# A graph network's first layer: direction factors behind the matrices, and a running maximum from rows spread by DMA

## The edit

- The first product's direction factors for its 64 scalars, and the y0 and direction factors of the second, are put on after the matrices. `val0` becomes `val0b` and `val0c`, which give four columns blocks (`pP`: one to be multiplied by the three directions, three already vectors); the head matrices become `hd0a`, `hd0b`, `hd0c`. TensorE turns 3 blocks of 128 columns in place of 4, and has 3 matrices for a group and product in place of 4. ScalarE scales the edge's weights and the second product by y0 (`weights_scaled`, `scaled_by_y0`) and spreads 8 head columns over three directions (`spread_over_axes`); VectorE adds them (`axes_added`) and weighs in two instructions. The gated vectors' dot runs on GpSimd over four columns blocks, its cross on VectorE.
- The maximum: TensorE turns the 8 columns of logits once, ScalarE copies them (`rows8`), SyncE stores 4 KB to DRAM, waits, and loads them spread over all 128 partitions (512 KB, `spread`). VectorE adds a mask and takes the maximum in one instruction for each head (`tensor_tensor_reduce` over 256 edges), which takes the old maximum in. Before, ScalarE and VectorE masked each head and group over 128 nodes (`xm`), TensorE turned four blocks, and VectorE reduced them.
- The one-hot of the destinations goes from VectorE (`is_equal`) to ScalarE (`Abs`, then `Relu(1 - x)`).
- The records are 93 columns wide in place of 90, since the directions are held twice and the squared length of a direction is added; GpSimd computes that, and ScalarE writes it into the staged records, in the first stage.

```diff
...
+    def logits_spread(i, u):
+        rows = logit_rows[u % 2]
+        sp.wait_ge(logits_copied.h, logits_copied.done(i, u))
+        sp.sem_inc(sp_tick, 1)
+        sp.dma_start(rows.rearrange("(r e) -> r e", r=8), rows8[0:8, u % 2, :]).then_inc(row_out.h, 16)
+        sp.wait_ge(row_out.h, row_out.done(i, u))
+        sp.sem_inc(sp_tick, 1)
+        sp.wait_ge(top.h, top.free(i, u, 1))
+        sp.sem_inc(sp_tick, 1)
+        every = bass.AP(tensor=rows.tensor, offset=rows.offset, ap=[[0, P], [256, 4], [1, 256]])
+        sp.dma_start(spread, every).then_inc(row_in.h, 16)
     for u in range(4):
         records(0, u, True)
...
+    def gated_dots(i, u):
+        po.wait_ge(gated.h, gated.done(i, u))
+        po.sem_inc(pool_tick, 1)
+        po.wait_ge(tp2_ready.h, tp2_ready.free(i, u, 1))
+        po.sem_inc(pool_tick, 1)
+        dots_pool(L, gated_v, dots2, 6, u % 4).then_inc(pooled2.h, 1)
...
+    def weights_scaled(i, u):
+        ac.wait_ge(w_ready.h, w_ready.done(i, u))
+        for g in range(G):
+            c = slice(224 * g + 64, 224 * g + 160)
+            last = nc.scalar.activation(pW[:, c], pW[:, c], ACT.Copy, scale=rec[:, u % 4, g, 2:3])
+        last.then_inc(w_scaled.h, 1)
...
+    def scaled_by_y0(i, u):
+        ac.wait_ge(vs_ready.h, vs_ready.done(i, u))
+        ac.wait_ge(gated.h, gated.done(i, u))
+        for g in range(G):
+            last = nc.scalar.activation(second[:, g, 128:320], second[:, g, 320:512], ACT.Copy,
+                                        scale=rec[:, u % 4, g, 2:3])
+        last.then_inc(y_scaled.h, 1)
...
+    def mask_turned(i, u):
+        ac.wait_ge(copied.h, copied.done(i, u))
+        ac.wait_ge(top.h, top.free(i, u, 2))
+        nc.scalar.activation(mb[:, u % 2], ohT[:, u % 4], ACT.Copy, bias=-NEG, scale=NEG)\
+            .then_inc(minus_ready.h, 1)
+    def one_hot(i, u):
+        s4 = u % 4
+        ac.wait_ge(rec_in[s4].h, rec_in[s4].at(i * 32 + 32))
+        for g in range(G):
+            last = nc.scalar.activation(apart[:, g, :], iota1[:, :], ACT.Abs, scale=-1.0,
+                                        bias=rec[:, s4, g, 0:1])
+        last.then_inc(turned_down.h, 1)
+        ac.wait_ge(turned_down.h, turned_down.done(i, u))
+        ac.wait_ge(summed.h, summed.free(i, u, 4))
+        nc.scalar.activation(oh[:, s4], apart, ACT.Relu, scale=-1.0, bias=unit[:, 0:1]).then_inc(oh_ready.h, 1)
...
+    def logits_row(i, u):
+        ac.wait_ge(logits_t.h, logits_t.done(i, u))
+        ac.wait_ge(row_out.h, row_out.free(i, u))
+        nc.scalar.activation(rows8[0:8, u % 2, :], pA[0:8, :], ACT.Copy).then_inc(logits_copied.h, 1)
+    def spread_over_axes(i, u):
+        ac.wait_ge(h_ready.h, h_ready.done(i, u))
+        ac.wait_ge(y_held.h, y_held.done(i, u))
+        ac.wait_ge(hw_ready.h, hw_ready.free(i, u))
+        for g in range(G):
+            for k in range(3):
+                last = nc.scalar.activation(qv[:, u % 2, g, :, 8 * k:8 * k + 8], pHv[:, g, :, 41:49],
+                                            ACT.Copy, scale=held_y[:, u % 2, g, k:k + 1])
+        last.then_inc(q_made.h, 1)
...
-    def heads(i, u, g):
+    def heads(i, u, g, end):
         pe.wait_ge(t2c.h, t2c.done(i, u, g + 1))
-        hd = pHv[:, g, :].rearrange("p (h f) -> p h f", h=4)
-        nc.tensor.matmul(hd[:, :, 0:16], mT2[:, g, 0:128], W["svlin0"][:, :], start=True, stop=True)
-        for k in range(3):
-            last = nc.tensor.matmul(hd[:, :, 16 + 8 * k:24 + 8 * k],
-                                    mT2[:, g, 128 * k + 128:128 * k + 256],
-                                    W["vvlin0"][:, :], start=True, stop=True)
-        if g == G - 1:
+        hd = pHv[:, g]
+        nc.tensor.matmul(hd[:, :, 1:49], mT2[:, g, 0:128], W["hd0a"][:, :], start=True, stop=False)
+        nc.tensor.matmul(hd[:, :, 1:33], mT2[:, g, 128:256], W["hd0b"][:, :], start=False, stop=False)
+        last = nc.tensor.matmul(hd[:, :, 33:49], mT2[:, g, 256:384], W["hd0c"][:, :],
+                                start=False, stop=True)
+        if end:
             last.then_inc(h_ready.h, 1)
...
     def logits_turned(i, u):
-        pe.wait_ge(xm_ready.h, xm_ready.done(i, u))
-        pe.wait_ge(top.h, top.free(i, u, 1))
-        for h in range(4):
-            last = nc.tensor.transpose(pX[:, 128 * h:128 * h + 128], xm[:, 1, h, :], ident[:, :])
-        last.then_inc(xm_t.h, 1)
+        pe.wait_ge(leak.h, leak.done(i, u))
+        pe.wait_ge(logits_copied.h, logits_copied.free(i, u, 1))
...
-    def weighed_y0(i, u):
-        w, v, y0 = weights(), vectors(msg[:, u % 2]), y0_of(u)
-        for g in range(G):
-            nc.vector.scalar_tensor_tensor(tp[:, 0, g, 0:64], w[:, g, 0:64], y0[:, g, :],
-                                           msg[:, u % 2, g, 0:64], ALU.mult, ALU.mult)
-            nc.vector.scalar_tensor_tensor(rows(0)[:, g, :, 64:96], v[:, g], y0[:, g, :],
-                                           w[:, g, 128:160].unsqueeze(1).to_broadcast([P, 3, 32]),
-                                           ALU.mult, ALU.mult)
...
+    def scalars_weighed(i, u):
+        ve.wait_ge(msg_ready.h, msg_ready.done(i, u))
+        ve.wait_ge(w_scaled.h, w_scaled.done(i, u))
+        ve.wait_ge(t1.h, t1.free(i, u, 1))
+        nc.vector.tensor_tensor(
+            pair_of_blocks(), weights()[:, :, 0:128].rearrange("p g (j c) -> p g j c", j=2),
+            msg[:, u % 2, :, 0:64].unsqueeze(2).to_broadcast([P, G, 2, 64]), ALU.mult)
...
+    def vectors_weighed(i, u):
+        nc.vector.tensor_tensor(rows(0), vectors(msg[:, u % 2]), axes(weights()[:, :, 128:160]), ALU.mult)
+    def dot_joined(i, u):
+        ve.wait_ge(pooled1.h, pooled1.done(i, u))
+        nc.vector.reduce_sum(t_sum[:, :, :], t_dot.rearrange("p g k c -> p g c k"), AX.X)\
+            .then_inc(joined1.h, 1)
...
     def gates(i, u):
-        nc.vector.tensor_tensor(
-            vsv[:, u % 2, :, 64:160].rearrange("p g (i c) -> p g i c", i=3),
-            pVv[:, :, 160:256].rearrange("p g (i c) -> p g i c", i=3),
-            th2[:, :, 64:96].unsqueeze(2).to_broadcast([P, G, 3, 32]), ALU.mult)\
-            .then_inc(gated.h, 1)
-    def spread(i, u):
-        ve.wait_ge(xm0_ready.h, xm0_ready.done(i, u))
-        ve.wait_ge(leak.h, leak.done(i, u, 3))
-        ve.wait_ge(xm_t.h, xm_t.free(i, u, 1))
-        for h in range(4):
+        ve.wait_ge(gate_step.h, gate_step.done(i, u))
+        ve.wait_ge(t2.h, t2.free(i, u, 1))
+        ve.wait_ge(summed.h, summed.free(i, u, 2))
+        for g in range(G):
             last = nc.vector.scalar_tensor_tensor(
-                xm[:, 1, h, :], mb[:, u % 2, 1, :], a4[:, u % 2, 1, h:h + 1], xm[:, 0, h, :],
-                ALU.add, ALU.max)
-        last.then_inc(xm_ready.h, 1)
-    def highest(i, u):
-        ve.wait_ge(xm_t.h, xm_t.done(i, u))
-        nc.vector.reduce_max(tm[:, :], pX[:, :].rearrange("p (h e) -> p h e", h=4),
-                             AX.X).then_inc(top.h, 1)
+                gated_v[:, g], th[:, u % 2, g, 64:96].unsqueeze(1).to_broadcast([P, 4, 32]), 1.0,
+                pPv[:, g], ALU.add, ALU.mult)
...
+    def gated_cross_plus(i, u):
+        nc.vector.tensor_tensor(t_cr[:, 1, :, 0:2, :], gated_v[:, :, 1:3, :], y_of(u, 2, 4), ALU.mult)
+        nc.vector.tensor_tensor(t_cr[:, 1, :, 2:3, :], gated_v[:, :, 0:1, :], y_of(u, 4, 5),
+                                ALU.mult).then_inc(crossed2.h, 1)
...
+    def gated_dot_halves(i, u):
+        ve.wait_ge(pooled2.h, pooled2.done(i, u))
+        nc.vector.tensor_tensor(halves, dots2[:, :, 0:2], dots2[:, :, 2:4], ALU.add)\
+            .then_inc(joined2.h, 1)
+    def gated_dot(i, u):
+        ve.wait_ge(joined2.h, joined2.done(i, u))
+        nc.vector.tensor_tensor(second[:, :, 0:32], halves[:, :, 0], halves[:, :, 1], ALU.add)
...
-    def raised(i, u):
-        ve.wait_ge(top.h, top.done(i, u))
-        ve.wait_ge(m_step.h, m_step.free(i, u, 1))
+    def raised_by_penalty(i, u):
+        ve.wait_ge(mnew_ready.h, mnew_ready.free(i, u, 1))
         ve.sem_inc(ve_tick, 1)
-        nc.vector.scalar_tensor_tensor(mnew[:, u % 2, :], mnew[:, (u + 1) % 2, :], pair_of(i, u), tm[:, :],
-                                       ALU.add, ALU.max).then_inc(m_step.h, 1)
-    def drop(i, u):
+        nc.vector.tensor_scalar(based[:, :], mnew[:, (u + 1) % 2, :], pair_of(i, u), None, ALU.add)\
+            .then_inc(m_step.h, 1)
+    def highest(i, u):
+        ve.wait_ge(row_in.h, row_in.done(i, u))
+        ve.sem_inc(ve_tick, 1)
+        ve.wait_ge(minus_ready.h, minus_ready.done(i, u))
+        ve.sem_inc(ve_tick, 1)
         ve.wait_ge(m_step.h, m_step.done(i, u))
         ve.sem_inc(ve_tick, 1)
-        nc.vector.scalar_tensor_tensor(mdiff[:, u % 2, :], mnew[:, (u + 1) % 2, :], pair_of(i, u),
-                                       mnew[:, u % 2, :], ALU.add, ALU.subtract)\
+        for h in range(4):
+            last = nc.vector.tensor_tensor_reduce(
```

(183 more changed lines are left out.)

398 lines of the change are left out of this document (191 added, 207 removed).

## The computation

```python
msg_s, msg_v = s_src[src] + s_dst[dst], v_src[src] + v_dst[dst]      # 64 scalars, 32 vectors of 3
w1 = rbf @ W_rbf                                                     # 224 weights of this edge
m1_s = [w_a*msg_s*y0, w_b*dot(msg_v, y1)/sqrt3]                      # 96 scalars
m1_v = [w_c*msg_s (x) y1, w_d*msg_v*y0, w_e*cross(msg_v, y1)/sqrt2]  # 128 vectors; y1 is the edge's direction
a = sum(leaky_relu(m1_s @ W_alpha) * alpha_dot)                      # one logit for each of 4 heads
ex = exp(a - segment_max(a, dst)); alpha = ex / segment_sum(ex, dst)
val_s, val_v = m1_s @ Ws_val, (m1_v @ Wv_val) * sigmoid(val_s @ Wg)
m2_s, m2_v = the same product of sigmoid(val_s), val_v and y, with weights of the layer, not of the edge
h = [m2_s @ Ws_vlin, m2_v @ Wv_vlin]                                 # 4 heads of 16 + 24 columns
agg = segment_sum(alpha * h, dst)
```

## Baseline

| | |
|---|---|
| median of three runs | 10028.24 us |
| the profiled execution, its time | 10025.29 us |
| its span, first to last instruction | 10023.6 us |
| mean granted TensorE clock | 0.939 |
| TensorE busy in matmuls | 8892.0 us (89%) |
| VectorE busy | 8738.0 us (87%) |
| ScalarE busy | 6941.7 us (69%) |
| GpSimd busy | 6578.3 us (66%) |
| DMA | 692.09 MB, mean 69 GB/s |

### One profiled run, no edit

How to read it: one execution, slowest core, us unless ns; L and a number is a source line. 1 busy time by engine, 2 the same in 40 slices (tenths; PEclk the granted TensorE clock), 3 DMA queues, 4 the chain that set the end, 5 groups by cost and what they waited for, 6 DMA issues and landing times. The chain is left out here.

```text
span 10023.6 us, 242037 instructions
## 1 busy us (share of the span) xinstructions
PE 8892.0 (89%) x47028; PEld 6332.3 (63%) x47029; DVE 8738.0 (87%) x31527; ACT 6941.7 (69%) x26312; POOL 6578.3 (66%) x9554
## 2 busy tenths in 40 slices
PE   7664399999999999999998999997899988999997
PEld 3323388888888888888885444446555556444445
DVE  8883299999999999999997999994688877999995
ACT  0002288888888888888875666663699976777774
POOL 4777777777777777777553666661477763666661
PEclk9895599999999999999998999996799999999996
DMA  6333222222222222222113444442233353444443
GB/s 247 106 112 114 60 37 37 37 37 37 38 37 37 37 37 37 37 37 37 22 18 92 95 94 94 95 93 39 57 76 76 76 62 88 94 95 95 95 93 55
DMA packets 1478208, 692.09 MB, mean 69 GB/s; under 512 B 1258638, under 2 KB 1349706, under 8 KB 1477962
## 3 DMA queue, kind: packets, MB, share of 16 engines
q0 software_dynamic: 219136, 411.56, 16.9%
q1 hardware_dynamic: 1245736, 274.26, 14.5%
q10 hardware_dynamic: 13218, 4.99, 0.2%
HBM read 515.04 MB, written 171.77 MB: 69 GB/s over the span
## 5 line engine op out<-in xcount | busy, mean ns | idle before, releaser
L1086 PE MATMUL bank<-tp,oh 128*128 128x480 f32 (+1 forms) x2640 | 1281.3, 567 | 173.1 <-DVE tp L1173 124.3
L994 POOL DMA_INDIRECT shared<-table,vsv x990 | 994.6, 1005 | 535.2 <-DVE tp L1173 173.8
L994 POOL DMA_INDIRECT shared<-table,hw x990 | 990.9, 1001 | 515.9 <-DVE tp L1173 216.2
L1078 PE MATMUL bank<-w_fc,hT 128*128 128x448 f32 (+1 forms) x2640 | 1168.5, 524 | 3.1 <-ACT hT L1012 3.1
L838 POOL DMA_INDIRECT rec_dst<-ACC x784 | 802.6, 1024 | 356.1 <-issue 245.8
L1712 POOL DMA_INDIRECT gat<-table,rec x880 | 887.8, 1009 | 220.5 <-issue 199.1
L1748 ACT ACTIVATE shared<-bank 128x512 f32<-128x512 f32 x1760 | 943.0, 586 | 124.0 <-PE bank L1823 117.3
L1699 POOL DMA_INDIRECT rec_src<-ACC x784 | 838.1, 1069 | 201.9 <-issue 186.0
L1823 PE MATMUL bank<-ident,tp 128*128 128x128 f32 x7040 | 932.7, 276 | 3.0 <-ACT tp L869 2.0
L994 POOL DMA_INDIRECT shared<-table,msg x660 | 660.6, 1001 | 326.4 <-issue 106.5
L1823 PEld LDWEIGHTS bank<-ident,tp 128*128 128x128 f32 x7040 | 830.4, 147 | 3.8 <-ACT tp L869 2.3
(11 more groups left out here) (299 smaller groups left out, 26162.4 us busy)
## 6 DMA issues: line engine op xcount, KB each, us to landing
rec_dst<-tp SPq DMA_DIRECT2D x44, 900.0 KB, 24.1
ACC<-in_attrs SPq DMA_DIRECT2D x56, 637.0 KB, 5.1
rec_src<-tp SPq DMA_DIRECT2D x44, 730.0 KB, 7.5
ACC<-in_attrs SPq DMA_DIRECT2D x196, 130.0 KB
shared<-table,vsv POOLq DMA_INDIRECT x990
shared<-table,hw POOLq DMA_INDIRECT x990
gat<-table,rec POOLq DMA_INDIRECT x880
rec_dst<-ACC POOLq DMA_INDIRECT x784
```

What stands on the lines that cost most here:

```text
L994: nc.gpsimd.indirect_dma_start(out=gatx[:, u % 4, g, 0:L.row], out_offset=None, in_=tables[L.n][:, :], in_offset=IOff(ap=heads[u][:, g, L. ...
L1078: nc.tensor.matmul(pW[u % 2][:, 0:G * WC], hT[:, u % 2, :], fc2[:, :], start=True, stop=True)\
L1086: done = nc.tensor.matmul(pS[u % 4][:, 0:TW], oh[:, u % 4, g, :], products[u % 4][:, g, 64:64 + TW], start=g == 0, stop=g == G - 1)
```

## Measured

The edit cost 0.93% of the run time.

The changed kernel takes 10126.31 us, the median of four runs (10117.03 to 10128.63), against 10030.59 us before in the same comparison: a ratio of 1.0093 (95% interval 1.008 to 1.0106). It is slower by 0.93%. The profiled execution has a span of 10115.1 us against 10023.6.

A forecast was written before the change was run, and what follows sets the result against it. The logits' loop through DRAM, not VectorE's work, was taken to set a step of 9.0 us: 0.2 x 440 = 84 us less, and 10 us more for wider records, gave 9955 us, range 9740 to 10230.

The forecast's parts named there:

- the way to the slower side: Layer 0's logits round trip takes 1 us more than summed, behind record loads: step 9.7 us, 10250 us; slower given 0.36.
- TensorE "has room": In layer 0 TensorE drops 4 of 16 turns, 4 matrices and 3 of 4 logit turns, so has room.
- The loop through DRAM: Logits go to DRAM and back before the next pair's maximum: 9.0 to 9.4 us a step, likeliest 9.0.
- the 84 us of saving: Layer 0's 440 steps each get 0.2 us shorter, at a likeliest step of 9.0 us.
- VectorE's saving: VectorE in layer 0 loses one-hot, masks, reduction and scaled products, gains fused passes: 0.6 us less a step, 8.2 to 8.3.
- ScalarE near 8.2 us: ScalarE saves copy time and masks, takes the one-hot, y0 scalings and six small spreads: about 8.2 us a step.
- The first stage: The wider records were forecast to cost 10 us more.
- If the loop is hidden: Case where the logits' trip through DRAM does not set layer 0's step: 8.6 us a step, 9780 us.

## Afterwards

### Why the prediction was right or wrong

The forecast was 9955 us and faster; the measured time is 10126.31, slower by 0.93%. It lies inside the range given (9740 to 10230), but on the other side, to which a chance of 0.36 was given. That it lies inside is luck and not the working: the way to the slower side that the forecast priced was a round trip 1 us longer than its sum, with a step of 9.7 us, and what came was a step of 9.35 us with a round trip of the forecast size and a lowered clock that no term stood for. Point by point:

- **TensorE "has room": this step failed.** It was reckoned that TensorE drops 4 of 16 turns (transposes), 4 matrices and 3 of 4 turns of the logits, and its room was put at no cost, without a reason. Its busy time in layer 0 did fall, from 974.72 to 868.16 of 1000 us. But it now idles for 1.24 us a step where it was 0.23, in one step 0.57 us before the turn of the logits and 0.65 us before the next inputs, and in 40 of the 127 steps between 2000 and 3200 us there is a stretch of some 3.4 us at half clock (1.2 GHz). Each such step took 9.81 us, the others 9.14. Seven transposes of the identity in each step's gaps, whose result nobody reads, brought the granted clock from 0.94 to 0.99 and the kernel from 1.0093 to 1.0024 of the time before. The Trainium skill, TensorE: Matmul & The Clock Gate, section "A second HAM failure mode: psum-queue depth-cycling", tells of a bf16 kernel in which short idle times between groups of matmuls make the clock swing between its two levels. This fp32 trace agrees, with 0.94 granted where it was 1.00.
- **The loop through DRAM: foreseen, its size right, its price taken at the low end; this step failed too.** The loop in which each pair's logits go to DRAM and back before the next pair's maximum was put at 9.0 to 9.4 us a step (1.6 us for the maximum, 1.1 for the logits, 0.8 for turn, copy and issue, 1.6 for the store, about 4 for the load of 512 KB; these add up to 9.1). In one measured step the legs were 2.85 us from the start of the maximum to the end of the next logits, 0.81 to the store, 1.48 to the load's issue and 3.87 to the next maximum, 9.01 in all. With seven idle transposes a step, which kept the clock up, the mean step was 9.22 us, inside those bounds. But the forecast took 9.0 as likeliest, on the argument that pieces of 4 KB might load quicker, which no row bore out: where the maximum waited for the load, it started 4.1 us after the load's issue. The middle of the bounds, 9.2, is a step no better than before, and the 84 us of saving, most of the forecast, hung on that choice (0.2 us in 440 steps is 88; 84 goes with 0.19). With the loads taken from the pair before, so that nobody waits for the round trip, the kernel fell from 1.0093 to 0.9968 of the time before. The Trainium skill, DMA: Bandwidth & Descriptors, section "Anatomy of one DMA — SWDGE (gpsimd) path", puts most of the fixed time of a transfer issued from GpSimd into the receipt from the target memory. The store here is issued from SyncE, has 4 KB, and still takes 1.48 us until the load behind it is issued; no run here divides that time.
- **VectorE's saving: the term was mis-sized.** 0.6 us a step less was forecast, 8.2 to 8.3 busy; it became 8.59 from 8.84, 0.25 less. The rows themselves were well judged: the busy times of all its rows, each row by itself, add up to 10.7 us a step against 11.3, 0.53 less. But a row's mean counts in full what overlaps with the next instruction. A part of what left were small instructions right behind each other, as the four masks of the kernel before:

```profile
2501.26 1.12 DVE L2080 SCALAR_TENSOR_TENSOR shared<-shared,a 128x128 f32<-128x128 f32 x4
```

Four of 338 ns took 1.12 us together, not 1.35. What leaves such a run gives less than its mean.
- **ScalarE near 8.2 us: wrong.** It is busy 7.0 us a step. The forecast paired it with VectorE as two engines near 8.3 us; no run shows it setting the step.
- **The first stage: 10 us forecast.** Layer 0's first sums start 17.8 us later in the profile of the change, and 9 to 11 later in the four kernels with idle transposes, without the round trip, or both, which have the same first stage. What makes the difference between them is not shown.
- **If the loop is hidden, 8.6 us a step: too low.** With the round trip taken out and the idle transposes in, at full clock, a step takes 8.93 us, VectorE busy for 8.54 of it.

The main cause of the outcome: the change takes some 103 us of work and waits out of layer 0, as the kernel without the round trip and with seven idle transposes shows (9936.55 us, 0.9910 of the time before), and gives back more in two ways. The wait for the logits' trip through DRAM costs 113 to 123 us, TensorE's lowered clock 58 to 67 us in layer 0, and 9 to 18 us come on top in the first stage. (The two costs go in pairs, 113 with 67 or 123 with 58: either pair turns the 103 us into the 77 us by which layer 0 became longer.) The round trip alone eats the saving (with the clock brought back the kernel was still at 1.0024 of the time before); the clock makes a loss of 0.24% one of 0.93%.

### What to carry to other kernels

Before work is taken from TensorE, ask what its idle time will do: here TensorE's lighter load lowered its clock, and seven useless transposes a step in its gaps were worth 70 us. A transfer through DRAM inside a running maximum is a loop: add up all its legs before the change, compare the sum with the step, and where the sum is about the step, forecast no gain. Take savings of an engine from its busy time counted once, or from starts in the timeline, and not from the means of overlapping instructions.

### What was not expected of the hardware

The clock fell although TensorE was busy for 87% of layer 0 and the gaps ahead of the fall shown were 0.57 and 0.65 us; the longest gap in 2000 us was 1.6. A step two later had gaps of 0.54 and 0.65 us and kept its full clock; what chooses the step is not shown. Each stretch of half clock was short (about 3.4 us), and the steps with one were 0.67 us longer. A maximum fused with an addition over 256 columns took 490 ns for each head, and its result a further instruction of 79 ns, which ran beside the next head's.
